# A windowed attention block with a recurrent gate: network sums on VectorE and GpSimd, mask on VectorE, early TensorE work

### What does this kernel compute?

```python
def attention(x):                       # x: (2, 1024, 256), layer-normed; 16 heads, 4 key heads, 128 each
    q, k, v = x @ Wq.T, x @ Wk.T, x @ Wv.T            # split in heads
    q, k = rms_norm(q, qn_w), rms_norm(k, kn_w)       # y * (1 + w)
    q, k = rope(q) * 128 ** -0.5, rope(k)
    scores = einsum('bhgtd,bhkd->bhgtk', q, k)
    scores = where((dist >= 0) & (dist <= 64), scores, float32.min)
    return softmax(scores) @ v ... @ Wo.T

def ffn(x):
    thought = layer_norm(x, in_gamma, in_beta)[:, -1, :] @ agg_w + agg_b     # one row of 256 per batch
    for _ in range(4):
        t = layer_norm(thought, pn_gamma, pn_beta)
        t = gelu(t @ d1_w + d1_b)                     # 256 -> 1024
        thought = thought + (t @ d2_w + d2_b)         # 1024 -> 256
    broadcast = (thought @ bc_w + bc_b)[:, None, :]
    gate = sigmoid(x @ gate_w + gate_b)
    return layer_norm(x + gate * broadcast, out_gamma, out_beta)

xn = layernorm(x)
x = x + attention(xn) * silu(ffn(xn))
```

### What does the change do?

The kernel gains units "warm" (two 128-column products of ones each) at the head of PE's list. The second product of the network is summed elementwise on DVE (six of eight slices of 128 hidden values) and GpSimd (two), and PE only adds over the partitions with 128-wide weights and a column of ones; the aggregation and the broadcast product are treated alike on DVE. The copy trow and the transposes d2T fall away. The mask is added by DVE in PSUM. The four rows of parameters come by a DMA that repeats them for each partition, in place of products with ones. Wq 2 is fetched ahead of d1w. All unit lists and the table of banks are new: both key products stand ahead of the queries, the probabilities' copies are all ACT's, their normalisation and the queries' scaling all GpSimd's.

```diff
+POOL_HIDDEN = 2
...
-    rep:0 rep:2 mean:0 xT:1 var:0 rep:1 xT:2 K:1 K:2 Q:0 xT:0 Q:4 V:1 aggm:0 V:2 mean:1 Q:1 var:1 K:0 d1:0 kT:2 Q:6
-    d1T:0 Q:3 T:1 Q:7 G:1 d2:0 Q:2 d2T:0 Q:5 mean:2 G:2 var:2 T:4 T:6 kT:1 T:3 T:0 kT:0 S:6 d1:1 S:3 d1T:1 T:5 S:4
-    T:2 S:1 S:5 X:6 d2:1 S:2 T:7 d2T:1 C:6 X:4 mean:3 S:0 var:3 X:5 C:4 X:2 S:7 d1:2 C:2 d1T:2 O:4 X:3 X:7 X:1 d2:2
-    C:1 d2T:2 C:3 mean:4 C:7 var:4 O:6 d1:3 O:7 d1T:3 X:0 C:5 d2:3 C:0 d2T:3 O:5 bc:0 O:0 O:2 O:1 O:3
+    warm:0 warm:1 rep:0 warm:2 xT:1 warm:3 warm:4 xT:2 K:1 mean:0 K:2 var:0 Q:0 V:2 Q:4 xT:0 aggm:0 Q:1 mean:1 K:0
+    var:1 Q:6 Q:7 d1:0 Q:3 d1T:0 G:1 T:0 Q:2 T:6 Q:5 T:1 kT:2 d2:0 kT:0 mean:2 T:4 kT:1 var:2 V:1 S:4 d1:1 T:7 d1T:1
+    T:3 S:6 T:5 S:3 T:2 S:0 d2:1 S:2 mean:3 S:5 var:3 X:4 S:1 S:7 X:6 d1:2 C:4 C:6 d1T:2 O:4 X:0 O:6 X:1 X:3 G:2
+    d2:2 X:2 mean:4 X:7 var:4 C:2 C:7 d1:3 C:0 d1T:3 O:7 O:0 O:2 d2:3 C:3 X:5 bc:0 O:3 C:5 C:1 O:5 O:1
...
-    rows:2 xTe:1 rows:1 xTe:2 ksq:1 ksq:2 qsq:0 qsq:4 ve:1 ve:2 qsq:1 ksq:0 zrow:0 kTe:2 qsq:6 gelu:0 qsq:3 qsq:7
-    gate:1 trow:0 qsq:2 qsq:5 gate:2 qTe:4 qTe:6 kTe:1 qTe:3 qTe:0 zrow:1 exp:6 gelu:1 exp:4 trow:1 exp:5 qTe:7
-    exp:2 exp:1 exp:3 exp:0 zrow:2 exp:7 gelu:2 pTe:7 trow:2 cTe:1 cTe:3 cTe:7 zrow:3 gelu:3 cTe:5 trow:3 cTe:0
-    silu:2 silu:1
+    xTe:1 xTe:2 ksq:1 ksq:2 qsq:0 ve:2 qsq:4 xTe:0 qsq:1 ksq:0 ve:0 qsq:6 qsq:7 zrow:0 qsq:3 gelu:0 qTe:0 qsq:2
+    qTe:6 rows:0 qTe:1 kTe:2 gate:1 qsq:5 kTe:0 qTe:4 kTe:1 ve:1 zrow:1 qTe:7 gelu:1 qTe:3 exp:4 qTe:2 qTe:5 exp:6
+    exp:3 pTe:4 exp:0 pTe:6 exp:1 zrow:2 exp:2 gelu:2 exp:7 exp:5 gate:2 pTe:2 pTe:0 pTe:7 pTe:1 pTe:3 cTe:7 zrow:3
+    cTe:0 gelu:3 cTe:3 pTe:5 cTe:5 cTe:1 silu:2 silu:1
...
-    stats:1 wplus:0 identb:0 stats:2 xn:1 cen:0 xn:2 fve:0 ft:0 stats:0 xn:0 tab:0 tab:2 krot:2 xTe:0 krot:1 tab:1
-    kcos:1 qrot:0 qrot:4 kadd:1 qcos:4 agg:0 qcos:0 qadd:4 qadd:0 cen:1 kcos:2 fve:1 kadd:2 ft:1 qrot:1 ve:0 qcos:1
-    krot:0 qadd:1 kcos:0 kadd:0 zz:0 qrot:6 qcos:6 qTe:1 qadd:6 qmul:6 qrot:3 gbias:1 qcos:3 qadd:3 qmul:3 th:0
-    cen:2 gbias:2 fve:2 qrot:5 qrot:2 qcos:5 ft:2 kTe:0 qadd:5 qcos:2 mx:6 qadd:2 qrot:7 mx:3 zz:1 qTe:5 qcos:7 mx:4
-    rinv:6 qTe:2 mx:1 qadd:7 mx:5 pTe:6 rinv:4 norm:4 mx:2 th:1 rinv:5 cTe:6 cen:3 pTe:4 rinv:2 fve:3 norm:2 pTe:5
-    ft:3 rinv:1 mx:0 pTe:2 rinv:3 mx:7 cTe:4 rinv:0 norm:0 cTe:2 zz:2 rinv:7 norm:7 pTe:3 pTe:1 th:2 cen:4 fve:4
-    ft:4 zz:3 pTe:0 th:3 thB:0 hb:0 gu:1 gu:2 gy:2 gst:2 gst:1 gz:2 gz:1 gg:2 so:2 gg:1 so:1 fin:1
+    stats:1 wplus:0 xn:1 stats:2 xn:2 cen:0 tab:0 fve:0 tab:2 ft:0 krot:1 stats:0 kcos:1 krot:2 kadd:1 kcos:2 xn:0
+    aggv:0 kadd:2 tab:1 agg:0 qrot:4 qrot:0 qcos:4 qcos:0 cen:1 qadd:0 fve:1 qrot:1 qadd:4 krot:0 ft:1 kcos:0 qrot:6
+    qcos:1 qcos:6 qadd:1 qadd:6 kadd:0 zz:0 qrot:3 qcos:3 d2v:0 qrot:7 gbias:1 qadd:3 th:0 qcos:7 cen:2 qadd:7 fve:2
+    qrot:5 qrot:2 qcos:5 ft:2 qadd:5 qcos:2 msk:4 qadd:2 zz:1 mx:4 d2v:1 msk:6 msk:3 rinv:4 mx:6 th:1 mx:3 cen:3
+    msk:0 fve:3 rinv:6 mx:0 msk:5 msk:1 ft:3 mx:1 msk:2 rinv:0 msk:7 mx:2 cTe:4 mx:7 zz:2 cTe:6 rinv:1 rinv:2 mx:5
+    rinv:3 d2v:2 rinv:7 gbias:2 th:2 rinv:5 cen:4 fve:4 ft:4 cTe:2 zz:3 d2v:3 th:3 bcv:0 hb:0 gu:1 gu:2 gy:2 gst:2
+    gst:1 gz:2 gz:1 gg:2 so:2 gg:1 so:1 fin:1
...
-    lrs:1 lrs:2 root:0 lrs:0 kr:1 kr:2 rq:0 rq:4 kmul:1 qmul:4 qmul:0 root:1 kmul:2 rq:1 kr:0 qmul:1 kmul:0 rq:6
-    rq:3 rq:7 rq:2 rq:5 root:2 qmul:5 qmul:2 norm:6 qmul:7 norm:5 root:3 norm:1 norm:3 root:4 gy:1 grs:2 grs:1 fin:2
+    lrs:1 lrs:2 root:0 kr:1 kr:2 lrs:0 rq:0 kmul:1 kmul:2 rq:4 rq:1 qmul:0 root:1 qmul:4 kr:0 rq:6 rq:7 qmul:6
+    qmul:1 kmul:0 d2p:0 rq:2 rq:3 qmul:3 rq:5 root:2 qmul:7 qmul:5 qmul:2 d2p:1 norm:4 root:3 norm:6 norm:0 norm:1
+    norm:3 d2p:2 norm:2 norm:7 norm:5 root:4 d2p:3 gy:1 grs:2 grs:1 fin:2
...
-        ones = sb("ones", [1, 128])
+        ones = sb("ones", [128, 128])
...
             sp.dma_start(Wk[:, 1], wk[:, 1]).then_inc(l_wk[1], 16)
-            sp.dma_start(xt[0:64, 0], x[0, 64:128]).then_inc(l_x[0], 16)
             sp.dma_start(Wq[:, 0], wq[:, 0]).then_inc(l_wq[0], 16)
             sp.dma_start(rope_s[:, :, 1:], rope[:, :, 1:]).then_inc(l_rope, 16)
+            sp.dma_start(xt[0:64, 0], x[0, 64:128]).then_inc(l_x[0], 16)
             sp.dma_start(rope_s[0:64, :, 0], rope[64:128, :, 0]).then_inc(l_rope0, 16)
             sp.dma_start(Wv[:, :, :], wv).then_inc(l_wv, 16)
             sp.dma_start(Wq[:, 1], wq[:, 1]).then_inc(l_wq[1], 16)
             sp.dma_start(agg_s[:, :, :], aggw).then_inc(l_agg, 16)
+            sp.dma_start(Wq[:, 2], wq[:, 2]).then_inc(l_wq[2], 16)
             sp.dma_start(d1_s[:, :, :], d1w).then_inc(l_d1, 16)
-            sp.dma_start(Wq[:, 2], wq[:, 2]).then_inc(l_wq[2], 16)
             sp.dma_start(maskt[:, :, :, :], masks).then_inc(l_mask, 16)
             sp.dma_start(Wq[:, 3], wq[:, 3]).then_inc(l_wq[3], 16)
             sp.dma_start(d2_s[:, :, :], d2w).then_inc(l_d2, 16)
             sp.dma_start(Wg[:, :, :], gw).then_inc(l_wg, 16)
             sp.dma_start(bc_s[:, :, :], bcw).then_inc(l_bc, 16)
+            sp.dma_start(rows_s[:, :, :], rows.unsqueeze(0).to_broadcast([128, 4, D])).then_inc(l_rows, 16)
             sp.dma_start(Wo[:, 0:4], wo[:, 0:4]).then_inc(l_wo[0], 16)
...
-            def replicate(i):
-                if i == 0:
-                    eng.wait_ge(p_init, 2)
-                    eng.wait_ge(l_wrows, 16)
-                    row = wrows_in[:, :]
-                else:
-                    eng.wait_ge(l_rows, 16)
-                    row = rows_in[:, 512 * (i - 1):512 * i]
-                bank_free(eng, "rep", i)
-                nc.tensor.matmul(bank_of("rep", i)[:, 0:row.shape[1]], ones[:, :], row, start=True,
+            def replicate():
+                eng.wait_ge(p_init, 1)
+                eng.wait_ge(l_wrows, 16)
+                bank_free(eng, "rep", 0)
+                nc.tensor.matmul(bank_of("rep", 0)[:, 0:2 * DH], ones[0:1, :], wrows_in[:, :], start=True,
                                  stop=True).then_inc(pe["rep"], 1)
+            def warm():
+                eng.wait_ge(p_init, 1)
+                for half in range(2):
+                    last = nc.tensor.matmul(net_turned[:, 128 * half:128 * half + 128], ones[:, :], ones[:, :], start=True, stop=True)
+                last.then_inc(pe["warm"], 1)
...
-                after_dve(eng, "identb", 0)
-                eng.wait_ge(l_mask, 16)
                 bank_free(eng, "S", s)
                 bank = bank_of("S", s)
                 keys = kTb[:, j, 128 * (n - 1):128 * (n - 1) + 192].rearrange("p (a c) -> p a c", c=64)
                 windows = [keys[:, 0:2][:, ::-1, :], keys[:, 1:3]]
-                nc.tensor.matmul(bank[:, :].rearrange("p (u b c) -> p u b c", u=2, b=2), identb[:, :],
-                                 maskt[:, n - 1].unsqueeze(2).to_broadcast([128, 2, 2, 128]), start=True, stop=False)
                 for u in range(2):
                     for b in range(2):
                         c = 2 * u + b
                         last = nc.tensor.matmul(bank[:, 128 * c:128 * c + 128].rearrange("p (a c) -> p a c", a=2),
-                                                qT[:, s, 128 * c:128 * c + 128], windows[u], start=False, stop=(c == 3))
+                                                qT[:, s, 128 * c:128 * c + 128], windows[u], start=True, stop=True)
...
             def net_agg():
-                after_dve(eng, "ft", 0)
-                eng.wait_ge(l_agg, 16)
+                after_dve(eng, "aggv", 0)
                 for m in range(DC):
-                    for c in range(DC):
-                        last = nc.tensor.matmul(NET[:, 2 * DC + m:2 * DC + m + 1], agg_s[:, c, 128 * m:128 * m + 128], ft[:, c, 0:1],
-                                                start=(c == 0), stop=(c == DC - 1))
+                    last = nc.tensor.matmul(net_agg_out[:, m:m + 1], sums[:, 0, 128 * m:128 * m + 128], ones[:, 0:1], start=True,
+                                            stop=True)
                 last.then_inc(pe["aggm"], 1)
             def net_d1(k):
@@ -569,35 +566,36 @@
                                                 d1_s[:, c, 256 * j:256 * j + 256], start=(c == 0), stop=(c == DC - 1))
                 last.then_inc(pe["d1"], 1)
+            def net_turn(k):
+                after_act(eng, "zrow", k)
+                for c in range(2):
+                    last = nc.tensor.transpose(net_turned[:, 128 * c:128 * c + 128], zrow[:, 128 * c:128 * c + 128],
+                                               identf[:, :])
+                last.then_inc(pe["d1T"], 1)
             def net_d2(k):
-                after_act(eng, "gelu", k)
-                eng.wait_ge(l_d2, 16)
-                for c in range(2):
-                    for j in range(4):
-                        last = nc.tensor.matmul(NET[STRIP * j:STRIP * j + STRIP, 0:256], hT[:, 2 * j + c, :],
-                                                d2_s[:, 2 * j + c, :], start=(c == 0), stop=(c == 1))
```

(183 more changed lines are left out.)

14 lines of the change are left out of this document (3 added, 11 removed).

### Where does the old version spend its time?

The page is one execution under the profiler, slowest core; times in us unless marked ns, Lnnn a source line. Parts: engine busy times, 40 slices in busy tenths (PEclk is TensorE's granted clock), DMA queues, the critical chain, the costliest instruction groups (busy, mean ns, idle before and its releaser), DMA issues.

```text
span 97.2 us, 1626 instructions; the slowest of 8 cores (94.5 to 97.2 us)
## 1 busy us (share of the span) xinstructions
PE 87.1 (90%) x496; PEld 57.7 (59%) x496; DVE 61.1 (63%) x151; ACT 48.1 (49%) x193; POOL 36.6 (38%) x62
## 2 busy tenths in 40 slices
PE   1832999999998799999999999999999999999960
PEld 1202444344642445455978979996868776878840
DVE  0440561058999999973899996999653203219780
ACT  0520140575225659836857999999944034120110
POOL 2330230455966958844725160465000200003630
PEclk9999999999999999999999999999999999999998
DMA  2879999999999810000000000000000000000003
GB/s 62 187 180 346 300 271 337 386 224 319 291 343 324 250 56 0 0 0 0 0 0 10 0 0 0 0 0 3 7 0 0 0 0 7 0 0 0 0 3 108
DMA packets 4061, 9.76 MB, mean 100 GB/s; under 512 B 594, under 2 KB 1811, under 8 KB 3796
## 3 DMA queue, kind: packets, MB, share of 16 engines
q1 hardware_dynamic: 3760, 9.57, 32.3%
q10 hardware_dynamic: 292, 0.08, 0.5%
HBM read 8.99 MB, written 0.26 MB: 95 GB/s over the span
## 4 chain that ended last, share of the span: by engine, by line
PE 77%; DMA 7%; POOL 5%; DVE 2%; issue 2%; ACTq 1%; ACT 1%; POOLq 0%; DVEq 0%
PE bank L393 15%; PE bank L530 15%; PE bank L519 8%; PE bank L494 7%; DMA colv<-cols 7%; PE bank L414 6%; PE net L568 4%; PE net L578 4%; PE bank L474 4%; PE bank L502 4%; PE bank L489 2%; POOL t L759 2%; PE bank L445 2%; PE net L585 2%; PE bank L463 1%
## 5 line engine op out<-in xcount | busy, mean ns | idle before, releaser
L651 ACT ACTIVATE junk<-bank 128x128 bf16<-128x128 f32 (+1 forms) x44 | 11.5, 276 | 11.7 <-PE bank L393 6.7
L393 PE MATMUL bank<-Wq,xT 128*128 128x512 f32 x32 | 15.4, 604 | 0.0
L530 PE MATMUL bank<-Wo,cT 128*128 128x256 f32 x64 | 14.9, 383 | 0.0
L530 PEld LDWEIGHTS bank<-Wo,cT 128*128 128x128 f32 x64 | 11.8, 190 | 2.2 <-ACT cT L659 0.8
L667 ACT ACTIVATE prob<-bank,nb 128x128 f32<-128x128 f32 x32 | 11.3, 421 | 0.0
L651 ACT ACTIVATION_READ_ACCUMULATOR junk<-bank 128x1 f32 (+1 forms) x44 | 9.1, 206 | 0.0
L779 POOL TENSOR_TENSOR frs<-fve,neghalf 128x1 f32<-128x1 f32 x5 | 3.2, 630 | 15.3 <-DVE fve L907 15.3
L494 PEld LDWEIGHTS bank<-kTb,qT 128*128 128x128 f32 x64 | 8.4, 192 | 0.2
L494 PE MATMUL bank<-kTb,qT 128*128 128x128 f32 x64 | 8.4, 275 | 0.0
L393 PEld LDWEIGHTS bank<-Wq,xT 128*128 128x128 f32 x32 | 5.5, 190 | 4.9 <-issue 4.7
L732 POOL TENSOR_TENSOR rq<-sse,neghalf 128x4 f32<-128x4 f32 x8 | 8.1, 1015 | 0.6
(11 more groups left out here) (115 smaller groups left out, 167.0 us busy)
## 6 DMA issues: line engine op xcount, KB each, us to landing
Wq<-wq SPq DMA_DIRECT2D x4, 512.0 KB, 11.1
Wo<-wo SPq DMA_DIRECT2D x4, 512.0 KB, 20.2
d_s<-d1w SPq DMA_DIRECT2D x1, 1024.0 KB, 12.1
d_s<-d2w SPq DMA_DIRECT2D x1, 1024.0 KB, 18.1
Wk<-wk SPq DMA_DIRECT2D x2, 256.0 KB, 5.7
Wv<-wv SPq DMA_DIRECT2D x1, 512.0 KB, 8.3
Vb<-Va SPq DMA_DIRECT2D x3, 128.0 KB, 10.0
xt<-x SPq DMA_DIRECT2D x2, 128.0 KB, 2.4
```

Source lines behind the costliest of these rows:

```text
L393: last = nc.tensor.matmul(dst, xT[:, n, c, :], w[:, c, :], start=(c == 0), stop=(c == DC - 1))
L530: last = nc.tensor.matmul(projected(n), cT[:, slot(CT_SLOTS, s), 128 * h:128 * h + 128], Wo[:, G * j + h, :], start=(s == first_of(n) and ...
L651: last = nc.scalar.activation(junk[rows_, at % 2, 128 * h:128 * h + 128], bank_of(of, i)[rows_, 128 * h:128 * h + 128], ACT.Square, accum_ ...
```

### How long did it take before?

| | before |
|---|---|
| median of 3 runs | 99.11 us (99.0 to 100.76) |
| time of the profiled execution | 99.01 us |
| span of its slowest core (others 94.5 to 95.8) | 97.2 us |
| PE busy | 87.1 us, 90% of the span |
| VectorE (DVE) busy | 61.1 us, 63% |
| ScalarE (ACT) busy | 48.1 us, 49% |
| GpSimd (POOL) busy | 36.6 us, 38% |
| PE busy in the first 9.0 us | 3.26 us |
| the 16 DMA engines busy, 9 to 34 us | 95% and more |
| Wg (the gate's weights): issued at, landing after | 10.12 us, 18.0 us |
| one DVE operation of 128x256 with a scalar and two inputs (L1031) | 484 ns |

### What was predicted before the run?

PE was taken to set the time from about 10 us to its last projection's end. 99.1 - 5 (start) - 5.5 (work leaving PE, broadcast, aggregation) + 1.5 (PE waiting on VectorE) = 90.1 us; predicted 90.0 us, 86.5 to 94.5.

### Faster or slower?

The edit cost 4.1% of the run time.

The changed kernel took 103.65 us (102.33 to 105.1, 4 runs) against 99.06 us (98.56 to 100.76): a ratio of 1.041, 95% interval 1.024 to 1.058. It is slower, where 90.0 us was predicted. On another chip (the third of this document), with more runs of the kernel before, the ratio was 1.0545 (1.0491 to 1.0599): 103.67 against 98.47 us. In some executions part of the cores have a lower granted clock and the time is some per cent longer; the ratios leave these out. The profiled execution took 102.33 us; the spans of its cores are 96.6 to 100.5 us, at a mean granted clock of 0.921 to 0.965, where before had 94.5 to 97.2 us at 0.996 to 1.000.

The account below looks back on a forecast made before the run.

Parts of the forecast that it names:

- The keys: Start of the kernel: key products expected at about 8 us instead of 13.49 us, counted as 5 us gained.
- the start: Up to the key products: nothing but their own weights stands before them, 5 us gained after part of 5.5 is lost.
- masks, broadcast and aggregation: Work leaving PE: eight masks about 2.1 us, the broadcast 0.4 us, and some from the aggregation.
- TensorE set the time to the end of its last projection: From about 10 us on, PE has hardly an idle stretch and the chain of waits runs through it.
- Each round of the network: Four rounds: 1.00 us product and 0.22 us transposes become four 0.12 us matmuls, saving 0.7 us each, 2.9 us in all.
- I allow 1.5 us for PE waiting on it: PE's waits on VectorE, which takes masks and sums though 93% busy in the middle: 1.5 us added to the time.
- sums and masks: VectorE's added load: eight masks of 0.7 us, four sums of seven operations, about 16 us, about as much given up.
- The strongest way to the other side: Middle: VectorE and GpSimd slow each other, scores wait; 10 us of new waits, 99.5 us; no chance of its own.

### Why was the prediction wrong?

The main cause of the measured outcome is the move of the network's second product from TensorE to VectorE and GpSimd. It lengthens a serial chain that TensorE has to wait for, and TensorE's clock falls to half behind some of the waits. Shown by one pair on one chip, where the kernel before took 98.47 us: with the product alone put back on TensorE, its units set in the lists, the changed kernel went from 103.67 to 95.22 us, 3.3 us under the kernel before.

Point by point, in the order of the prediction:

- The keys were expected at about 8 us. Right: 8.31 us in place of 13.49, and done 6.1 us earlier. That this is worth 5 us at the end was too much. The sum had 7.6 us for all but the second product (5 us for the start, 2.6 us for masks, broadcast and aggregation). In the version with the product back on TensorE, where nothing else of the change is undone, all of that brought 3.3 us. Its slowest core did the key products 5.4 us earlier than that of the kernel before (done at 13.82 and 19.17 us), the network's first product 3.2 us earlier (28.93 and 32.15) and the broadcast product 4.0 us earlier (81.99 and 85.94). Behind that product both kernels take 8.0 to 8.1 us to their last operation. First the kernel before, where the chain of waits has TensorE's last output products in this stretch, then the version with the product back on TensorE, where it has only VectorE and GpSimd:

```profile
86.81 7.13 PE bank L530 x32
...
94.42 0.43 DVE silu_s L949
```

```profile
81.99 0.71 PE net L590 x2
...
82.80 0.44 DVE hb L1030
...
90.35 0.42 DVE silu_s L965
```

  The prediction had TensorE set the time to the end of its last projection. But the end came as much earlier as the broadcast product did: time taken from TensorE counts only where it brings that product forward.
- Each round of the network was to save 0.7 us, with four small matmuls of 0.12 us each. Mis-sized. They took 0.22 us each, the first 0.38, and 1.04 us a round in the chain, against 1.00 + 0.22 us before, so 0.2 us was saved. The 0.12 us was read from a matmul of 2 columns that used weights of 128x128, but from a single one between larger ones; four in a row, each with new weights of its own, go at 0.22 us. A recorded piece of them, for one column, stands beside a load of 128x128 weights that is recorded with 190 ns.
- "I allow 1.5 us for PE waiting on it", on VectorE. This is the step that failed. The seven operations of a sum were counted into VectorE's load and not as latency between the GELU and the next norm. Measured on the chain, the third round's sum took 5.4 us (67.04 to 72.49) and the fourth's 4.1 us (83.20 to 87.33), and PE stood still for 4.7 us before the four addings in the first profile and for 5.0 us on the chip of the pair. The load was too low as well: sums and masks were put at 16 us (the stated terms, 8 x 0.7 and 28 x 0.48, make 19) and balanced by what VectorE gave up. They took 17.8 and 5.3 us, and VectorE's busy time rose from 61.1 to 71.2 us.
- Nothing in the prediction had the clock. Behind some of those waits the granted clock was 0.50, that is 1.2 GHz. Keeping TensorE busy in the waits with nineteen useless matmuls took 5.3 us off, 103.67 to 98.37 us, so this was the larger part of the 8.45 us. The remaining 3.15 us are mostly the longer way itself: cores that showed no such stretch any more still took 95.0 us, against 92.1 with the product on TensorE.
- The strongest way to the other side was named as "VectorE and GpSimd slow each other in the middle" and new waits, 99.5 us. Such slowing is in the trace, in the sums rather than at the scores, and the low clock came on top. A timeline of the profile after shows the collision (start us, us, what):

```profile
67.04 2.14 DVE L956 TENSOR_TENSOR sums<-d_s,hs 128x256 f32<-128x256 f32 x2 [0.68 <-ACT hs L684]
...
67.68 1.22 POOL L763 TENSOR_TENSOR psums<-d_s,hs 128x512 f32<-128x512 f32 x1
...
68.98 0.79 POOL L765 TENSOR_TENSOR psums<-psums 128x256 f32<-128x256 f32 x1
...
69.10 2.92 DVE L959 SCALAR_TENSOR_TENSOR sums<-d_s,hs,sums 128x256 f32<-128x256 f32 x4
```

  Two operations of VectorE that last 0.43 us each at best take 2.14 us, and four of 0.47 us take 2.92 us, while GpSimd works on its share and on probabilities. An estimate from these best times (2 x 0.43, 6 x 0.47, 0.42 for the last add) has all eight slices on VectorE alone in 4.1 us; with GpSimd's help the third sum took 5.4 us and the fourth 4.1. So by the estimate the share given to GpSimd gained nothing, and in the third round the two engines together were slower; no run tried VectorE alone. The Trainium skill, "SBUF — State Buffer", section "Who interferes with whom", has VectorE operations with two inputs in SBUF contend with GpSimd operations that read SBUF, and lists tensor_scalar among those that can do so as well. The traces agree with both: a median of 1190 ns against 426 at best for the two-tensor form, and still 1060 ns when the same product was written with one tensor and a scalar, a form that took 335 ns in the aggregation, beside a small operation of GpSimd only.

The first profile also has a clock of 0.81 between 18 and 31 us. It does not explain the loss, and no run ties it to the early start. The warming products added alone to the kernel before changed it from 111.28 to 111.73 us and left its cores at full clock at 0.994 to 0.998, if 1.5 us slower; and on another chip the changed kernel showed no 0.81 and lost 5.45%. In the first profile it did cost something: 13 us at 0.81 are 2.5 us of work at the full clock, on four of the eight cores, less on two more. What set it off there was not found.

### What carries over to other kernels?

A unit moved off the busiest engine has to be priced twice: by what it adds to the load of the engine that takes it, and by its latency on the chain that has to come back. Here 1.0 us of TensorE became 4 to 5.4 us of a serial chain, for a saving of 0.2 us. Where a change opens gaps in TensorE's work, price the low clock behind the gap too; one run with matmuls of no use in the waits shows most of its share. And look at what follows the last product of a serial chain: where other engines need as long from there as TensorE does, time freed on TensorE stops counting.

### What did the runs show of the hardware?

- On the slowest core of the first profile, idle time of 0.8 us between 36 and 42 us and of 2.3 us between 66 and 74 us was followed by stretches at a granted clock of 0.50. The 0.8 us between 50 and 58 us and about 1 us at 86 to 87 us were not; which gaps were followed by one differed from core to core.
- A VectorE product of 128x256 lasted 426 ns at best and up to 1336 ns with GpSimd at work. Writing it with a scalar operand did not free it (a median of 1060 ns).
- The kernel before took 98.5, 99.1 and 111.3 us on three chips, on the last with two to six cores, in pairs, at a mean clock of 0.84 to 0.86, near the 13/16 that the Trainium skill, "TensorE: Matmul & The Clock Gate", section "Seeing it yourself", gives for its peak-current limiter; the records agree with that rate (0.81). On such cores the changed kernel without warming products took 102.6 us on average, the one with the product back on TensorE 102.5 us, and the kernel before 108.5 us, while at full clock the product's place made 8.45 us. With TensorE slow, its waits for the sums were 0.8 us in place of 5.0. The first two differ in the warming products too, which on such cores added 0.9 us to the kernel before. What the move costs thus depends on the clock that the chip grants.
- Busy from 1 us on with products of ones, TensorE in the kernel before still took 6.00 us for its two key products, their pieces 0.85 us apart, where two query products of the same shape take 3.4 us, 0.43 us a piece; the recorded clock says 1.00 there. The rate has to be read from the spacing of matmuls, not from that column alone, at the start of a trace. Why the same products were followed by a faster second key product in the changed kernel (1.84 us) was not tried.
